# Attention scores from a 64-row matmul and 11 accumulated rows, maximum matmuls at partitions 64 to 127, first expert matrix loaded last

## The edit

The 72 product rows are cut into 64 rows (all but the last 8) and those 8; the 8 rows and the three rows of the maximum form a second matmul of 11 rows, accumulated into the same bank. The 11 rows of one head of a pair lie at partition 0 and of the other at partition 32 of buffers within the space of `w1`, the experts' first matrix, which is therefore loaded behind the last score. The 64 rows are loaded twice: at partitions 0 to 63 for the scores and at 64 to 127 for the maxima. A maximum now uses 64 rows of the 72. The heads of a pair are 0 and 2, 1 and 3. Score and maximum matmuls alternate. In the opening the keys are loaded from ScalarE's queue.

```diff
-KROWS = ROWS + PARTS
+MAIN = (ROWS - D)
+REST = D + PARTS
...
+        q_rest, k_rest = [[w1[:, n * 4 + at:n * 4 + at + 2, :].rearrange("p e f -> p (e f)").bitcast(BF16).rearrange(
+            "p (n x) -> p n x", n=2) for n in range(2)] for at in (0, 2)]
...
+        def load_q(eng, grp, slot, base, done):
+            b, g = grp // GROUPS, grp % GROUPS
+            heads = bass.ds(g * GH, GH)
+            for half in range(2):
+                eng.dma_start(q_mem[slot][base:base + 48, half, :], ...).then_inc(done[slot], 16)
+                eng.dma_start(q_mem[slot][base + 48:base + MAIN, half, :], ...).then_inc(done[slot], 16)
+        def load_k(eng, grp, slot, base, done):          # three DMAs into k_mem[slot][base:base + MAIN]
+        def load_rest(eng, grp, slot):                   # per side of a pair: q_rest and k_rest, 8 rows at 32 * side
...
             def load_rows(grp, slot, stored):
...
+                load_q(sp, grp, slot, 0, rows_ready)
+                load_k(sp, grp, slot, 0, rows_ready)
+                load_rest(sp, grp, slot)
+            def load_max_rows(grp, slot, done, stored):
+                hold(sp, s["parts_out"], stored * PARTS_DMAS * 16, s["sp_passed"])
+                hold(sp, s["max_ready"], done * MAX_BLOCKS, s["sp_passed"])
+                load_q(sp, grp, slot, MAIN, max_in)
+                load_k(sp, grp, slot, MAIN, max_in)
...
-            load_rows(0, 0, 2)
-            load_rows(1, 1, 2)
+            load_q(sp, 0, 0, MAIN, max_in)
+            load_q(sp, 0, 0, 0, rows_ready)
+            load_rest(sp, 0, 0)
             sp.dma_start(x_all[:, :, :], ...)
             store_parts(2, parts_first[2])
+            load_q(sp, 1, 1, MAIN, max_in)
+            load_k(sp, 1, 1, MAIN, max_in)
             load_max(0, 0, 0)
-            sp.dma_start(w1[:, :, :], W1.rearrange("e d f -> d e f")).then_inc(s["ld_ffn"], 16)
+            load_q(sp, 1, 1, 0, rows_ready)
+            load_k(sp, 1, 1, 0, rows_ready)
+            load_rest(sp, 1, 1)
...
             def macro(m, rows, proj, more):
                 load_max(4 * m + 1, 0, 1)
+                if rows:
+                    load_max_rows(2 * m + 2, 0, 4 * m + 2, m + LEAD if proj else 2 * B)
...
                 load_max(4 * m + 3, 1, 1)
+                if rows:
+                    load_max_rows(2 * m + 3, 1, 4 * m + 4, m + LEAD if proj else 2 * B)
...
+            for slot in range(2):
+                sp.wait_ge(score_ready[slot], 4 * MACROS * KT)
+            sp.dma_start(w1[:, :, :], W1.rearrange("e d f -> d e f")).then_inc(s["ld_ffn"], 16)
...
-                nc.tensor.matmul(block_ps[n][:, :], q_rows[slot][0:ROWS, half, q:q + P],
-                                 k_rows[slot][0:ROWS, h, n * HALF:(n + 1) * HALF],
+                nc.tensor.matmul(block_ps[n][:, :], q_mem[slot][MAIN:P, half, q:q + P],
+                                 k_mem[slot][MAIN:P, h, n * HALF:(n + 1) * HALF],
                                  start=True, stop=True).then_inc(s["max_ready"], 1)
...
+            def score_main(u, kt, pr, side, slot, half):
+                if side == 0:
+                    pe.wait_ge(exp_done[pr], u * KT + kt + 1)
+                h = pr + 2 * side
+                nc.tensor.matmul(score[pr][:, side, :], k_mem[slot][0:MAIN, h, kt * P:(kt + 1) * P],
+                                 q_mem[slot][0:MAIN, half, h * HALF:(h + 1) * HALF], start=True, stop=False)
+            def score_rest(kt, pr, slot, half):
+                for side in range(2):
+                    rows = slice(32 * side, 32 * side + REST)
+                    ins = nc.tensor.matmul(score[pr][:, side, :], k_rest[slot][rows, pr, kt * P:(kt + 1) * P],
+                                           q_rest[slot][rows, half, pr * HALF:(pr + 1) * HALF], start=False, stop=True)
                 ins.then_inc(score_ready[pr], 1)
...
+                        score_main(u, kt, 0, 0, slot, half)
                         max_blocks(block_plan[kt][:1])
+                        score_main(u, kt, 0, 1, slot, half)
                         if kt == 0:
+                            pe.wait_ge(s["max_rows"], (u + 1) * 32)
+                        score_rest(kt, 0, slot, half)
+                        score_main(u, kt, 1, 0, slot, half)
                         max_blocks(block_plan[kt][1:2])
+                        score_main(u, kt, 1, 1, slot, half)
+                        score_rest(kt, 1, slot, half)
+                        max_blocks(block_plan[kt][2:3])
...
+            load_k(act, 0, 0, MAIN, max_in)
+            load_k(act, 0, 0, 0, rows_ready)
```

More of the change, by code:

```diff
@@ L100, in build @@
         k_mem = [sb(f"k_mem{n}", [P, GH, S], BF16) for n in range(2)]
-        q_rows, k_rows = [t[0:KROWS] for t in q_mem], [t[0:KROWS] for t in k_mem]
         v_grp = [sb(f"v_grp{n}", [P, KT, GH, VW]) for n in range(2)]
@@ L106, in build @@
         row_max = sb("row_max", [P, 16])
-        max_cut = sb("max_cut", [P, PARTS, 16], BF16)
+        max_cut = sb("max_cut", [P, 2, PARTS, 8], BF16)
         max_rows_s = sb("max_rows_s", [PARTS * 16, P], BF16)
@@ L198, in build @@
         names = """ld_w ld_x ld_xT ld_const ld_ffn consts_pool consts_dve consts_k
-            proj_done v_kept qk_kept part_steps parts_out rows_ready0 rows_ready1 v_ready0 v_ready1 max_ready max_done maxT_ready max_steps max_rows
+            proj_done v_kept qk_kept part_steps parts_out rows_ready0 rows_ready1 max_in0 max_in1 v_ready0 v_ready1 max_ready max_done maxT_ready max_steps max_rows
             score_ready0 score_ready1 exp_done0 exp_done1 pv_done ctx_ready
@@ L203, in build @@
             row_sent0 row_sent1 row_sent2 row_sent3 step_in0 step_in1 step_in2 step_in3 step_in4 step_in5
-            x1_kept pad_steps pad_sent dump_sent table_steps table_ready dve_passed pool_passed xsT_done xsT_out h_done gate_done hid_steps y_done
+            x1_kept pad_steps pad_sent dump_sent table_steps table_ready dve_passed pool_passed sp_passed xsT_done xsT_out h_done gate_done hid_steps y_done
             y_steps w1_ready y_sent0 y_sent1 y_sent2 y_loaded0 y_loaded1 y_loaded2 y_loaded3 add_steps scale_steps fin_done out_done0 out_done1 out_done2 out_done3 pool_steps""".split()
@@ L210, in build @@
         rows_ready = [s[f"rows_ready{k}"] for k in range(2)]
+        max_in = [s[f"max_in{k}"] for k in range(2)]
         v_ready = [s[f"v_ready{k}"] for k in range(2)]
@@ L218, in build @@
         block = ctx.enter_context(nc.Block())
-        PART_STEPS, PARTS_DMAS, ROWS_DMAS = 4, 2 * PARTS, 2 + PARTS
+        PART_STEPS, PARTS_DMAS, ROWS_DMAS = 4, 2 * PARTS, 11
+        MAX_DMAS = 7
         NORM_STEPS, LN_STEPS, ROUTE_STEPS, CHOOSE_STEPS, PLACE_STEPS, MAX_STEPS = 2, 3, 4, 4, 7, 6
@@ L254, in macro_loops @@
                     run(m, proj, epi, first, last)
+        def load_q(eng, grp, slot, base, done):
+            b, g = grp // GROUPS, grp % GROUPS
+            heads = bass.ds(g * GH, GH)
+            for half in range(2):
+                eng.dma_start(q_mem[slot][base:base + 48, half, :],
+                              q_dram[bass.ds(b, 1), 0:2, :, half, heads, :].rearrange("b i d h q -> (b i d) (h q)").unsqueeze(1)
+                              .to_broadcast([2 * D, PARTS, GH * HALF])).then_inc(done[slot], 16)
+                eng.dma_start(q_mem[slot][base + 48:base + MAIN, half, :],
+                              q_dram[bass.ds(b, 1), 2, :, half, heads, :].rearrange("b d h q -> (b d) (h q)").unsqueeze(1)
+                              .to_broadcast([D, 2, GH * HALF])).then_inc(done[slot], 16)
+        def load_k(eng, grp, slot, base, done):
+            b, g = grp // GROUPS, grp % GROUPS
+            heads = bass.ds(g * GH, GH)
+            for i in range(2):
+                at = base + i * PARTS * D
+                eng.dma_start(k_mem[slot][at:at + PARTS * D, :, :].rearrange("r h t -> r (h t)"),
+                              k_dram[bass.ds(b, 1), :, :, heads, :].rearrange("b d j h t -> (b d j) (h t)")
+                              ).then_inc(done[slot], 16)
+            eng.dma_start(k_mem[slot][base + 48:base + MAIN, :, :].rearrange("r h t -> r (h t)"),
+                          k_dram[bass.ds(b, 1), :, 0:2, heads, :].rearrange("b d j h t -> (b d) j (h t)")
+                          ).then_inc(done[slot], 16)
+        def load_rest(eng, grp, slot):
+            b, g = grp // GROUPS, grp % GROUPS
+            for side in range(2):
+                heads = bass.ds(g * GH + 2 * side, 2)
+                eng.dma_start(q_rest[slot][32 * side:32 * side + D, :, :],
+                              q_dram[bass.ds(b, 1), PARTS - 1, :, :, heads, :].rearrange("b d n h q -> (b d) n (h q)")
+                              ).then_inc(rows_ready[slot], 16)
+                eng.dma_start(k_rest[slot][32 * side:32 * side + D, :, :].rearrange("r h t -> r (h t)"),
+                              k_dram[bass.ds(b, 1), :, PARTS - 1, heads, :].rearrange("b d h t -> (b d) (h t)")
+                              ).then_inc(rows_ready[slot], 16)
```

(64 more changed lines are left out.)

## What the kernel has to compute

```python
q, k, v = (split_heads(_tlin(x, w, s, b)) for each of q, k, v)   # float32, 16 heads of 8
scores = jnp.einsum('bhqd,bhkd->bhqk', q, k) / jnp.sqrt(8)
attn = jax.nn.softmax(scores, axis=-1)
ctx = jnp.einsum('bhqk,bhkd->bhqd', attn, v)
x = _layernorm(x + _tlin(ctx, w_o, s_o, b_o))
...
pr, idx = jax.lax.top_k(xt @ Wr + br, 2)
y = y + ((silu(xt @ W1[e] + b1[e]) * (xt @ W2[e] + b2[e])) @ W3[e] + b3[e]) * cw[:, e:e + 1]   # for each expert
x = _layernorm(x + y)
```

## Baseline

| | |
|---|---|
| median of 3 runs | 1220.01 us |
| the profiled execution, its own time | 1219.33 us |
| its span in the profile | 1217.5 us |
| first score matmul of attention to the end of the last step (chain of waits) | 79.6 to 900.8 us, 821 us |
| TensorE (PE) matmuls busy | 1070.6 us, 88% |
| VectorE (DVE) busy | 914.6 us, 75% |
| ScalarE (ACT) busy | 691.4 us, 57% |
| maximum reductions (line 802), 1024 | 664.6 us, 683 ns each |
| 75-row score matmuls (line 426), 1024 | 308.3 us, 383 ns each |
| 72-row maximum matmuls (line 412), 1024 | 392.5 us, 400 ns each |
| bytes moved by DMA | 83.02 MB, mean 68 GB/s |

### Profiler output for the unedited kernel

The page is one execution under the profiler, slowest core; times in us unless marked ns, Lnnn a source line. Parts: engine busy times, 40 slices in busy tenths (PEclk is TensorE's granted clock), DMA queues, the critical chain, the costliest instruction groups (busy, mean ns, idle before and its releaser), DMA issues.

```text
span 1217.5 us, 24639 instructions
## 1 busy us (share of the span) xinstructions
PE 1070.6 (88%) x6468; PEld 475.7 (39%) x6469; DVE 914.6 (75%) x2499; ACT 691.4 (57%) x1069; POOL 356.3 (29%) x755
## 2 busy tenths in 40 slices
PE   3589999999999999899999989999984399999970
PEld 1022222222333333233332222232233399999960
DVE  3578888888888889688888868888737366666656
ACT  1016666666666766566666656666762255555534
POOL 5001101011333433233332222332235233333335
PEclk8559999999999999899999989999985599999985
DMA  4740111102012011101202010110020344444436
GB/s 117 173 157 1 40 37 40 40 12 65 6 45 77 13 45 40 44 5 44 70 11 44 7 44 7 42 46 8 18 67 13 108 154 158 160 156 162 157 119 174
DMA packets 65444, 83.02 MB, mean 68 GB/s; under 512 B 11984, under 2 KB 46544, under 8 KB 64208
## 3 DMA queue, kind: packets, MB, share of 16 engines
q1 hardware_dynamic: 59424, 72.39, 20.8%
q0 software_dynamic: 4496, 9.52, 2.4%
q10 hardware_dynamic: 1440, 0.14, 0.1%
HBM read 39.31 MB, written 18.43 MB: 47 GB/s over the span
## 4 chain that ended last, share of the span: by engine, by line
PE 79%; DVE 9%; issue 3%; DMA 3%; SPq 2%; POOL 2%; ACT 0%; POOLq 0%; DVEq 0%; ACTq 0%
PE block_ps L412 22%; PE acc L437 20%; PE score L426 15%; PE score L594 10%; DVE block_max L802 6%; PE block_ps L602 3%; PE acc L602 2%; PE misc L445 1%; PE misc L403 1%; DMA k_mem<-k_dram 1%; POOL sum_scale L1310 1%; DMA ctx_all<-in_xT 1%; PE misc L454 0%; PE misc L419 0%; PE misc L404 0%
## 5 line engine op out<-in xcount | busy, mean ns | idle before, releaser
L802 DVE TENSOR_REDUCE block_max<-block_ps 128x1 f32<-128x512 f32 x1024 | 664.6, 683 | 141.4 <-PE block_ps L412 129.4
L695 ACT ACTIVATE probs<-score 128x1024 f32<-128x1024 f32 x512 | 502.4, 1022 | 302.4 <-PE score L426 301.9
L412 PE MATMUL block_ps<-k_mem,q_mem 72*128 72x512 bf16 x1024 | 392.5, 400 | 46.9 <-DMA k_mem<-k_dram 23.4
L426 PE MATMUL score<-q_mem,k_mem 75*128 75x512 bf16 x1024 | 308.3, 383 | 0.3 <-ACT probs L695 0.2
L437 PE MATMUL acc<-probs,v_grp 128*9 128x512 f32 x2048 | 272.0, 603 | 0.4 <-ACT probs L695 0.4
L412 PEld LDWEIGHTS block_ps<-k_mem,q_mem 72*128 72x128 bf16 x1024 | 95.6, 99 | 448.4 <-DVE block_max L802 406.6
L426 PEld LDWEIGHTS score<-q_mem,k_mem 75*128 75x128 bf16 x1024 | 100.8, 99 | 81.1 <-ACT probs L695 6.5
L594 PE MATMUL score<-xT_s,k_mem 128*128 128x128 f32 x960 | 122.3, 279 | 4.2 <-DVE xT_s L1045 2.0
L594 PEld LDWEIGHTS score<-xT_s,k_mem 128*128 128x128 f32 x960 | 114.8, 195 | 7.0 <-ACT k_mem L723 6.3
L1295 POOL DMA_INDIRECT y_disp<-y_s,dest_s x72 | 68.6, 953 | 156.8 <-DVE y_s L1064 132.3
L728 ACT ACTIVATE probs<-score,k_mem 128x128 f32<-128x128 f32 x192 | 54.7, 368 | 71.1 <-PE score L594 71.1
(11 more groups left out here) (243 smaller groups left out, 901.6 us busy)
## 6 DMA issues: line engine op xcount, KB each, us to landing
k_mem<-wb SPq DMA_DIRECT2D x48, 324.0 KB
q_mem<-q_dram SPq DMA_DIRECT2D x32, 288.0 KB
k_mem<-k_dram SPq DMA_DIRECT2D x48, 192.0 KB
q_mem<-wb SPq DMA_DIRECT2D x24, 324.0 KB
x_s<-x_disp SPq DMA_DIRECT2D x72, 65.0 KB
ctx_all<-y_disp SPq DMA_DIRECT2D x16, 256.0 KB, 4.1
q_dram<-parts SPq DMA_DIRECT2D x18, 128.0 KB, 2.4
k_dram<-parts SPq DMA_DIRECT2D x18, 128.0 KB, 2.3
```

Source lines behind the costliest of these rows:

```text
L412: nc.tensor.matmul(block_ps[n][:, :], q_rows[slot][0:ROWS, half, q:q + P], k_rows[slot][0:ROWS, h, n * HALF:(n + 1) * HALF], start=True, s ...
L426: ins = nc.tensor.matmul(score[pr][:, hh, :], k_rows[slot][:, h, kt * P:(kt + 1) * P], q_rows[slot][:, half, h * HALF:(h + 1) * HALF], sta ...
L695: nc.scalar.activation(probs[:, kt % 2, 2 * pr:2 * pr + 2, :], score[pr][:, :, :], ACT.Exp, scale=SCALE).then_inc(exp_done[pr], 1)
L802: nc.vector.tensor_reduce(block_max[:, odd, i % 2, i // 2:i // 2 + 1], block_ps[i % 2][:, :], AX.X, ALU.max).then_inc(s["max_done"], 1)
```

## Measured

Run time went up by 9.3%.

The changed kernel takes 1332.51 us (median of 4 runs, 1329.76 to 1339.57) against 1219.63 us: a ratio of 1.0934, with a 95% interval of 1.089 to 1.0978. The change makes the kernel slower by 113 us. The profiled execution took 1331.86 us, its span is 1330.1 us, 112.6 us above the span before, and TensorE is busy for 90% of it.

The account below looks back on a forecast made before the run. Attention, some 821 of 1217.5 us, was taken as bound by the loop of blocks and reductions. Savings of 13 us in its steps, 8 in projection steps and 3 in the opening sum to 24 us: 1196 us, range 1168 to 1226.

Parts of the forecast that it names:

- A plain step is closed by the loop over the block banks: Attention's plain step: reductions freeing banks for maximum blocks, then context matmuls, set its 3.13 us, not TensorE's sum of work.
- the 0.05 us that I took: Plain attention step: saving per step from a third block starting at most 0.07 us sooner; x 256 = 13 us.
- Six passes of about 0.21 us replace eight: Score and context passes of an attention step: if row groups overlap, six passes do for eight, mostly landing in reduction waits.
- The lighter TensorE should absorb 8: Attention steps with a projection, 3.52 us instead of 3.13: 8 us of their excess should go.
- The 20 us of excess: Attention steps with a projection: together about 821 - 256 x 3.13 = 20 us above plain steps.
- the strongest way to the other side: Attention steps: changing row use drains the array, or row groups hardly overlap; 0.5 us a step, 1350 us; slower 0.20.
- the 1350 priced for the failing overlap: Attention steps: four more passes of 0.21 us, less 0.3 us of slack; half overlap would give about 1250 us.
- In the opening I took 3 us off: Opening: only maximum rows awaited, keys issued in parallel from ScalarE's queue; 3 of 9.41 us saved.
- The doubled loads and the expert matrix loaded last cost nothing: Loads: doubled ones issued a dozen steps ahead, expert matrix with over 50 us to land; no cost.

## Looking back

### Why the prediction was wrong

The prediction was 1196 us, 24 us faster; measured were 1332.51 us, 113 us slower, outside its range of 1168 to 1226 us.

The main cause of the measured outcome is the change of array shape between neighbouring matmuls. Matmuls that contract 64 rows, 11 rows and more than 64 rows use TensorE's array in different shapes, and the context matmuls, with 9 outputs each in four places, have a shape of their own. At each change between matmuls of 512 columns the next matmul starts 0.31 to 0.33 us behind the one before, where it starts 0.21 to 0.23 us behind one of its own shape: about 0.1 us each time. Its weights are then loaded 0.30 us behind the start in front (at 113.00 us in the kernel after, for a start at 112.70), and within one shape 0.01 us behind it (at 112.48 for a start at 112.47). The change raised the number of such changes of shape from two to six in a plain step of attention, and to eight in a step with a transpose or projection. Shown by experiment: in the kernel before, maxima from 64 rows in place of 72 add four changes to a plain step, six to one with an extra stage, and nothing else, and take it from 1219.79 to 1319.03 us, while maxima from 65 rows add none and leave it at 1223.24 us. In the changed kernel, remainders that contract 64 rows take four changes a step out again, at the price of two more streams, and bring 1332.51 down to 1271.75 us; of 60 us in the profiles 34 lie in the units at full clock, and 21 are shorter stretches at half clock, whose cause is open.

The Trainium skill, TensorEngine Tiling (Array Packing), section Key Properties, says that "Changing tiling mode (not just tile) drains the TensorE". The traces here agree: at a change the next weights are loaded 0.30 us behind the last start and not 0.01, and the price is about 0.1 us for matmuls of 512 columns at full clock.

Point by point:

- A plain step is closed by the loop over the block banks and not by TensorE's work: right. It went from 3.13 to 3.11 us, less than the 0.05 us that I took.
- "Six passes of about 0.21 us replace eight": this is the step that failed, in both of its factors. The row groups do overlap, to 0.01 us. But the block in front of the context matmuls follows the remainders and overlaps with nothing, and in a step with an extra stage the block behind the context matmuls stands alone too, since the stage comes between it and the first score. Such a step has eight starts beside its extra stage, as before; a plain one has seven. And five of the six changes in a plain step take 0.31 to 0.33 us to the next start; the sixth, behind the context matmuls, costs what it did before (0.98 us from their first start).
- "The lighter TensorE should absorb 8" us of the excess in steps with a projection: the opposite. TensorE was heavier, its slack of about 0.3 us in a step was gone, and each extra stage came on top in full, with two more changes of shape of its own. A step with projection went from 3.49 to 4.19 us, one with four transposes from 3.26 to 3.91 us. Of 112.6 us in the profiled execution, about 92 are the longer units of eight steps at full clock. Some 83 of these lie in units that compute maxima, each with at least one such step, and none of them in plain steps; 9 lie in the last two units, whose last 14 steps compute no maxima, so that their score matmuls have nothing to overlap with and the remainders come on top: such a step takes 2.69 us where it took 2.29. The 20 us of excess that the sum gave to such steps was itself a balance: steps with any extra stage held about 13 us, stretches at half clock 15.6 more, the last two units, which compute fewer maxima, are 15 us shorter, and the rest lies at the two ends.
- I named the drain as the strongest way to the other side, but joined it to a failing overlap, priced only that, and gave slower a chance of 0.20. Six changes of 0.1 us could have been counted from the kernel before: its block in front of the context matmuls takes 0.31 us to the next start (99.71 to 100.02 us), 0.1 us more than a stream of 512 columns. That the measured 1332.51 us lies near the 1350 priced for the failing overlap is luck: the overlap holds.
- In the opening I took 3 us off; it took 2 us more. The wait for the first rows is 11.52 us in the chain of waits, for 9.41:

```profile
32.99 11.52 DMA q_mem<-q_dram
```

- The doubled loads and the expert matrix loaded last cost nothing: right outside the opening. From the last context matmul to the end it is 316.0 us before and 316.7 us after, and no wait for rows shows in the steps.

A part that I had not thought of is the clock. In the opening and in the middle of both kernels TensorE is granted half its clock (1.2 instead of 2.4 GHz) for a stretch, and in the kernel after these stretches are longer. The 0.97 to 1.00 given with the profile before holds for windows as long as 200 us, and hides them. All four runs of the kernel after show a lower mean clock than those of the kernel before, 0.909 to 0.917 for 0.923 to 0.926. The first unit of eight steps exceeds the next ones by 6.7 us for 1.1 us before, and two stretches in the middle cost 26 us for 14.5 us: together about 17 of the 112.6 us, on top of the 92. A window inside such a stretch (its length, busy us of PE, PEld, DVE, ACT, POOL, then granted clock, DMA share, GB/s), of the kernel before and then of the one after:

```profile
495.00:505.00 10.00, 9.45 (x35) 3.10 (x36) 5.95 (x20) 2.63 (x3) 2.77 (x8) 0.51 0.15 42
```

```profile
550.00:570.00 20.00, 20.00 (x71) 3.80 (x70) 9.19 (x17) 7.07 (x10) 5.02 (x10) 0.50 0.02 7
```

Why they last longer was not tried, and stays open. The other runs show that it is not the main part: in the kernel with maxima from 64 rows the two stretches in the middle cost about 17 us, hardly more than before, and it is nevertheless 99 us slower than before.

### What to carry to other kernels

Before cutting a contraction so that matmuls fit beside each other in the array, write down the order of matmuls with their shapes and count the changes: here each costs about 0.1 us, half a stream of 512 columns, so an overlap that saves one stream is eaten by two changes. Keep neighbours in one shape, if need be by contracting more rows than the product has (maxima from 65 rows instead of 64 were worth 96 us here; remainders padded with zero rows from 11 to 64 were worth about 34 us at full clock), and count as overlapped only pairs that stand next to each other in program order in every kind of step. Where two engines are nearly equally loaded, look at the steps that carry extra work: the plain step with maxima of this kernel did not get slower at all.

### What the runs showed of the hardware

- One row of contraction less, 64 for 65, in 1024 matmuls among others of 75 rows cost 96 us together (1319.03 for 1223.24 us). The single records stay the same (0.39 us either way); it is seen only between the starts.
- Matmuls of 64 rows at partitions 0 to 63 and at 64 to 127 start within 0.01 us of each other even though both load weights of 128 columns, and a block can slide under a pair of streams in the other row group (in the kernel whose remainders contract 64 rows at 326.39 us, between starts at 326.08 and 326.51).
- The four transposes of 128 columns took 0.44 us between neighbours of their own shape and 0.59 us between 64-row matmuls, so that a short stage pays the change relatively most.
